# Products of ones into an unread bank of TensorE, a reordered beginning, and the expert map made by partition

**Trace summary.** The page is one execution under the profiler, slowest core; times in us unless marked ns, Lnnn a source line. Parts: engine busy times, 40 slices in busy tenths (PEclk is TensorE's granted clock), DMA queues, the critical chain, the costliest instruction groups (busy, mean ns, idle before and its releaser), DMA issues.

```text
span 1640.5 us, 32641 instructions
## 1 busy us (share of the span) xinstructions
PE 1552.2 (95%) x9600; PEld 1356.0 (83%) x9601; DVE 1165.5 (71%) x2417; ACT 753.0 (46%) x2001; POOL 502.4 (31%) x656
## 2 busy tenths in 40 slices
PE   6899999999999999999999999999983999999994
PEld 5689898988989898988989898988963878778883
DVE  5777776777768777777768677777765856666663
ACT  3455354535355353535445453535442634444442
POOL 2112121112212121122212111221203767666664
PEclk8999999999999999999999999999995999999997
DMA  9111110110111111110110111010304755566654
GB/s 323 33 39 40 45 58 32 45 51 32 45 39 38 45 58 38 38 51 32 45 45 34 49 51 48 29 51 19 102 32 160 204 106 102 104 105 114 114 102 78
DMA packets 71466, 113.77 MB, mean 69 GB/s; under 512 B 8336, under 2 KB 34192, under 8 KB 71440
## 3 DMA queue, kind: packets, MB, share of 16 engines
q0 software_dynamic: 18928, 39.66, 13.4%
q1 hardware_dynamic: 52512, 73.79, 13.3%
HBM read 76.92 MB, written 36.50 MB: 69 GB/s over the span
## 4 chain that ended last, share of the span: by engine, by line
PE 80%; issue 5%; DVE 4%; DMA 3%; POOLq 2%; POOL 2%; ACT 2%; DVEq 0%; ACTq 0%; SPq 0%
PE bank L629 22%; PE bank L630 21%; PE bank L631 21%; PE bank L763 4%; DMA rows_out<-ysb,ids 2%; PE bank L801 2%; PE bank L694 1%; PE bank L693 1%; PE bank L682 1%; PE bank L956 1%; DMA xg<-xn_rows,idg 1%; PE bank L673 1%; PE bank L672 1%; PE bank L792 1%; POOLq L1898 1%
## 5 line engine op out<-in xcount | busy, mean ns | idle before, releaser
L1018 ACT ACTIVATE tT_hi<-bank 128x512 fp32r<-128x512 f32 x256 | 152.4, 596 | 228.6 <-PE bank L763 167.4
L1034 ACT ACTIVATE probs<-probs,negmax 128x128 f32<-128x128 f32 x512 | 199.0, 391 | 98.3 <-DVE negmax L1299 96.8
L1842 POOL TENSOR_TENSOR rotc<-rotc,rots 128x256 f32<-128x256 f32 x64 | 47.2, 738 | 584.6 <-DVE rots L1344 584.6
L1259 DVE TENSOR_TENSOR tT_lo<-bank,tT_hi 128x512 fp32r<-128x512 f32 x256 | 174.1, 687 | 49.2 <-ACT tT_hi L1018 46.9
L629 PE MATMUL bank<-Bo_hi,tT_hi 128*128 128x512 f32 x512 | 205.0, 400 | 0.2 <-DVE tT_lo L1259 0.2
L630 PE MATMUL bank<-Bo_lo,tT_hi 128*128 128x512 f32 x512 | 202.4, 395 | 0.0
L631 PE MATMUL bank<-Bo_hi,tT_lo 128*128 128x512 f32 x512 | 202.1, 395 | 0.0
L1934 POOL DMA_INDIRECT rows_out<-ysb,ids x72 | 127.6, 1772 | 79.1 <-DMA rows_out<-ysb,ids 26.4
L630 PE MATMUL bank<-kvT_lo,q_abs 128*128 128x128 f32 x512 | 141.5, 276 | 0.0
L631 PE MATMUL bank<-kvT_hi,q_abs 128*128 128x128 f32 x512 | 140.7, 275 | 0.0
L1294 DVE SCALAR_TENSOR_TENSOR probs<-bank,rstd,outside 128x512 f32<-128x512 f32 x128 | 95.6, 747 | 52.9 <-PE bank L631 52.9
(11 more groups left out here) (246 smaller groups left out, 4463.2 us busy)
## 6 DMA issues: line engine op xcount, KB each, us to landing
xn<-x_t SPq DMA_DIRECT2D x16, 512.0 KB, 3.6
xin<-x SPq DMA_DIRECT2D x16, 512.0 KB, 4.3
x<-x SPq DMA_DIRECT2D x32, 256.0 KB, 2.5
rows_out<-x SPq DMA_DIRECT2D x32, 256.0 KB, 2.0
xn_rows<-xn SPq DMA_DIRECT2D x32, 256.0 KB, 2.0
wi<-L_ffn_wi SPq DMA_DIRECT2D x16, 512.0 KB, 4.5
xn<-ctx SPq DMA_DIRECT2D x15, 512.0 KB, 3.6
up_r<-W_up SPq DMA_DIRECT2D x4, 1024.0 KB, 13.4
```

Of the source, the lines that this page charges most:

```text
L1018: act.activation(dst, o[:, n0:n1], ACT.Copy).then_inc(hi_done, 1)
L1034: ins = act.activation(probs[:, h, :], probs[:, h, :], ACT.Exp, bias=negmax[:, h:h + 1], accum_out=rowsum[:, h:h + 1])
L1259: ins = dve.tensor_tensor(dst, o[p0:p1, n0:n1], hi_part.bitcast(F32), ALU.subtract)
L1842: pool.tensor_tensor(c_[:, :, 0:h], c_[:, :, 0:h], s_[:, :, h:R], ALU.subtract).then_inc(rot_done, 1)
```

**Old kernel.**

| | us |
|---|---|
| median of 3 timed runs | 1651.88 |
| lowest, highest | 1647.84, 1655.28 |
| the profiled execution's own time | 1642.21 |
| its span | 1640.5 |
| PE busy in the span | 1552.2 (95%) |
| DVE, ACT, POOL busy | 1165.5, 753.0, 502.4 |
| mean granted clock of TensorE (1 is full) | 0.979 |

**Computes.**

```python
# x, ctx: (32, 128, 512); seg_id: (32, 128); 16 heads
xn = layernorm(x)
kv_c = ctx @ W_kvc                      # 128 wide
q_c  = xn @ W_dq                        # 192 wide
q_nope, q_rope = q_c @ W_uq, rope(q_c @ W_qr)
k_nope, v, k_rope = kv_c @ W_uk, kv_c @ W_uv, rope(kv_c @ W_kr)
scores = (q_nope @ k_nope.T + q_rope @ k_rope.T) * scale
good = (k <= seg_id) & (k >= seg_id - 8)
x = x + softmax(where(good, scores, -1e30)) @ v @ W_o
xf = layernorm(x)                       # 4096 rows
top_logits, top_idx = top_k(xf @ w_gate, 2)
w = softmax(top_logits)
for e in range(8):                      # rows sorted by expert
    y_e = (silu(rows_e @ wi_0[e]) * (rows_e @ wi_1[e])) @ wo[e]
return x + sum_k w_k * y_k
```

**Change tried.** There are four parts. (1) A helper issues bfloat16 products of a tile of ones, 128 rows by 512 columns, into a bank that nobody reads, at seven places of PE's order. (2) In the prologue the rope weights are loaded before the first block of up weights and split into halves before the split of queries and keys; the constants and the first mask are made earlier on DVE; two folds change places; and the last wait asks for fewer banks. (3) The map of tiles is made with one tile on each of 128 partitions (8 elements to an operation instead of 608), and PE turns its three columns into rows. (4) The table of constants is narrower.

```diff
-    wa14 wa15 wb12 qa6 wb13 qa7 wb14 wb15""".split()
+    wa14 wa15 wb12 qa6 qa7 wb13 wb14 wb15""".split()
...
# sync
+            load_rope()
             load_up(0)
-            load_rope()
...
# tensor
+            def idle_products(n, k):
+                for _ in range(n):
+                    pe.matmul(ps[k][:, :], ones[:, :], ones[:, :].unsqueeze(1).to_broadcast([P, 4, P]),
+                              start=True, stop=True, skip_group_check=True)
...
# in the last group
+                else:
+                    idle_products(10, 1)
                 turn_out(u, r, g, 1)
...
+                else:
+                    idle_products(6, 1)
                 count_ranks(u, r, g)
...
# beginning
+            pe.wait_ge(consts_ready, 1)
+            idle_products(15, 0)
             latents(u, 0, 0, cT_hi, cT_lo)
...
             fill(u, "wm", ins)
+            idle_products(9, 0)
             wait_drained(pe, u, "wm", 0)
             queries(u, 0, 0)
...
-            for k in U_PRO.end:
+            for i in range(8):
+                wait_drained(pe, U_PRO, f"qa{i}", 0)
+            for k in (2, 3, 4):
                 pe.wait_ge(drained[k], U_PRO.end[k])
...
# between attention and experts
+            idle_products(24, 1)
+            pe.wait_ge(map_made, 1)
+            for k in range(3):
+                ins = pe.matmul(ps[0][0:1, k * P:(k + 1) * P], t_map[:, k:k + 1], ident, start=True, stop=True,
+                                skip_group_check=True)
+            ins.then_inc(map_turned, 1)
             pe.wait_ge(map_ready, 1)
+            idle_products(14, 2)
             turn_tokens(0, 1, 0)
+            idle_products(5, 2)
             turn_tokens(1, 1, 0)
...
# scalar, beginning
-            q_high(u, 0)
-            hi(u, "kvc", 0, flat(kv_hi[:, :, :]), 0, GT)
             act.wait_ge(w_qr, 32)
             act.activation(wqr0_hi[:, :], wqr0_r[:, :], ACT.Copy).then_inc(hi_done, 1)
             act.activation(wqr1_st[:, :], wqr1_r[:, :], ACT.Copy).then_inc(hi_done, 1)
+            q_high(u, 0)
+            hi(u, "kvc", 0, flat(kv_hi[:, :, :]), 0, GT)
...
# vector, beginning
+            dve.memset(ones[:, :], 1.0).then_inc(consts_ready, 1)
...
             latents_low(hs, u, 0)
+            constants()
+            weights_low("wqr0", wqr0_lo[:, :], wqr0_r[:, :], wqr0_hi[:, :]).then_inc(rope_split, 1)
+            weights_low("wqr1", wqr1_st[64:P, :], wqr1_r[64:P, :], wqr1_st[64:P, :]).then_inc(rope_split, 1)
+            mask(0, 0)
             q_low(hs, u, 0)
             keys_low(hs, u, 0, 0)
...
# vector, the map
-            chain(dve.tensor_tensor(t_ge[:, :, :], tile_no.unsqueeze(1).to_broadcast([1, E, AHEAD]),
-                                    by_tile(begins[:, :]), ALU.is_ge))
-            dve.tensor_reduce(t_exp[:, :], by_expert(t_ge), AX_X, ALU.add)
+            chain(dve.tensor_scalar(t_ge[:, :], begins[:, :], tile_no, None, ALU.is_le))
+            dve.tensor_reduce(t_exp[:, :], t_ge[:, :], AX_X, ALU.add)
...
+            dve.tensor_scalar(t_map[:, 2:3], t_map[:, 2:3], float(PADCOL), None, ALU.min).then_inc(map_made, 1)
+            dve.wait_ge(map_turned, 1)
+            for k, to in enumerate((exp_of, wait_of, col_of)):
+                ins = dve.tensor_copy(to[:, :], ps[0][0:1, k * P:k * P + AHEAD])
+            ins.then_inc(map_ready, 1)
```

More of the change, by code:

```diff
@@ L59 @@
 PADCOL = E * SLOTS
-C_ID, C_COS, C_SIN, C_KPOS, C_TOK, C_IOTA8, C_PAD, C_TILE = (int(n) for n in np.cumsum(
-    [0, P, R, R, L + LOOKBACK, 4, 8, 1]))
-C_END = C_TILE + AHEAD
+C_ID, C_COS, C_SIN, C_KPOS, C_TOK, C_IOTA8, C_PAD, C_TILE, C_LANDED, C_END = (int(n) for n in np.cumsum(
+    [0, P, R, R, L + LOOKBACK, 4, 8, 1, 1, 1]))
+assert AHEAD <= P
 def constant_table():
@@ L82, in constant_table @@
     t[:, C_PAD] = T + p
-    t[:, C_TILE:C_END] = np.arange(AHEAD)
+    t[:, C_TILE] = p
+    t[:, C_LANDED] = 8 * (p + p % 2)
     return t, (p[:, None] < p[None, :]).astype(f32)
@@ L137 @@
     qt11 wa5 wa6 wa7 wb4 qa0 wb5 qa1 wb6 wb7 wa8 wa9 wa10 wa11 wb8 qa2 wb9 qa3 wb10 qa4 wb11 qa5 wa12 wa13
-    wa14 wa15 wb12 qa6 wb13 qa7 wb14 wb15""".split()
-PRO_SPLITS = """wkvc ctx x wdq kv qc kvc wqr0 wqr1 wa0 wa1 wa2 wa3 krt wb0 qt00 wb1 qt01 wb2 qt10 wb3 wa4
+    wa14 wa15 wb12 qa6 qa7 wb13 wb14 wb15""".split()
+PRO_SPLITS = """wkvc ctx x wdq kv wqr0 wqr1 qc kvc wa0 wa1 wa2 wa3 krt wb0 qt00 wb1 qt01 wb2 qt10 wb3 wa4
     qt11 wa5 wa6 wa7 wb4 qa0 wb5 qa1 wb6 wb7 wa8 wa9 wa10 wa11 wb8 qa2 wb9 qa3 wb10 qa4 wb11 qa5 wa12 wa13
-    wa14 wa15 wb12 qa6 wb13 qa7 wb14 wb15""".split()
+    wa14 wa15 wb12 qa6 qa7 wb13 wb14 wb15""".split()
 LAST_NAMES = [n for n in BODY_NAMES if n[:2] in OWN_KINDS]
@@ L191, in xattn_moe_program @@
         prefill = sb("prefill", [P, SLOTS, 2], I32)
+        ones = sb("ones", [P, P], BF16)
         ident = cst[:, C_ID:C_ID + P]
@@ L223, in xattn_moe_program @@
         tri = sb("tri", [P, P], BF16)
-        ones = sb("ones", [P, P], BF16)
         qs = sb("qs", [P, B], F32)
@@ L316, in xattn_moe_program @@
         listed = sb("listed", [P, PADCOL + 1, 2], I32)
[L317 to L324, removed]
+        cnt_i = sb("cnt_i", [P, E], I32)
+        cnt_f = sb("cnt_f", [P, E], F32)
+        begins = sb("begins", [P, E], F32)
+        ends = sb("ends", [P, E], F32)
+        t_ge = sb("t_ge", [P, E], F32)
+        t_at = sb("t_at", [P, 2, E], F32)
+        t_exp = sb("t_exp", [P, 1], F32)
+        t_beg = sb("t_beg", [P, 1], F32)
+        t_end = sb("t_end", [P, 1], F32)
+        t_new = sb("t_new", [P, 1], F32)
+        t_map = sb("t_map", [P, 3], F32)
         exp_of = sb("exp_of", [1, AHEAD], I32)
         col_of = sb("col_of", [1, AHEAD], I32)
-        t_new = sb("t_new", [1, AHEAD], F32)
-        t_even = sb("t_even", [1, AHEAD], F32)
         wait_of = sb("wait_of", [1, AHEAD], I32)
@@ L332, in xattn_moe_program @@
         wos = sb("wos", [P, E * WO], F32)
-        t_ge, t_at = (wi[0:1, EARLY * WI + i * E * AHEAD:EARLY * WI + (i + 1) * E * AHEAD].bitcast(F32)
-                      .rearrange("p (e t) -> p e t", e=E) for i in range(2))
         xg = [[sb(f"xg{s}{k}", [P, D], F32) for k in range(2)] for s in range(2)]
@@ L408, in xattn_moe_program @@
         map_step = sem("map_step")
+        map_made = sem("map_made")
+        map_turned = sem("map_turned")
         map_ready = sem("map_ready")
@@ L934, in _ @@
                 fold_up(h)
[L935 to L939, removed]
+            fold_out(12)
+            absorbed_first(6)
+            absorbed_first(7)
+            for h in (13, 14, 15):
+                fold_out(h)
             pe.wait_ge(consts_ready, 3)
             pe.wait_ge(kz_ready, 2)
-            for k in U_PRO.end:
+            for i in range(8):
+                wait_drained(pe, U_PRO, f"qa{i}", 0)
+            for k in (2, 3, 4):
                 pe.wait_ge(drained[k], U_PRO.end[k])
@@ L1195, in _ @@
                 folded_up(h)
[L1196 to L1200, removed]
+            folded_out(12)
+            absorbed(u, 0, 6)
+            absorbed(u, 0, 7)
+            for h in (13, 14, 15):
+                folded_out(h)
             with act.Fori(0, G - 1) as g:
@@ L1495, in constants @@
                 dve.tensor_copy(tri[:, :], tri_r[:, :]).then_inc(consts_ready, 1)
-                dve.memset(ones[:, :], 1.0).then_inc(consts_ready, 1)
                 dve.nop(nofuse=True).then_inc(mask_ready, 2)
@@ L1619, in _ @@
             latents_low(hs, u, 0)
+            constants()
+            weights_low("wqr0", wqr0_lo[:, :], wqr0_r[:, :], wqr0_hi[:, :]).then_inc(rope_split, 1)
+            weights_low("wqr1", wqr1_st[64:P, :], wqr1_r[64:P, :], wqr1_st[64:P, :]).then_inc(rope_split, 1)
+            mask(0, 0)
             q_low(hs, u, 0)
             keys_low(hs, u, 0, 0)
-            weights_low("wqr0", wqr0_lo[:, :], wqr0_r[:, :], wqr0_hi[:, :]).then_inc(rope_split, 1)
-            weights_low("wqr1", wqr1_st[64:P, :], wqr1_r[64:P, :], wqr1_st[64:P, :]).then_inc(rope_split, 1)
             folded_up(0)
@@ L1650, in _ @@
             folded_out(7)
+            stats_in(0)
             for h in (8, 9, 10, 11):
@@ L1655, in _ @@
                 absorbed(hs, u, 0, i)
-            constants()
-            stats_in(0)
-            mask(0, 0)
             mask(0, 1)
@@ L1661, in _ @@
                 folded_up(h)
[L1662 to L1666, removed]
+            folded_out(12)
+            absorbed(hs, u, 0, 6)
+            absorbed(hs, u, 0, 7)
+            for h in (13, 14, 15):
+                folded_out(h)
             dve.wait_ge(spare_st, 16)
@@ L1682, in chain @@
                 dve.wait_ge(map_step, n[0])
-            chain(dve.tensor_scalar(cnt_f[:, :], base[0:1, :], float(P - 1), None, ALU.add))
+            chain(dve.tensor_scalar(cnt_f[:, :], base[:, :], float(P - 1), None, ALU.add))
             chain(dve.tensor_copy(cnt_i[:, :], cnt_f[:, :]))
@@ L1694, in _ @@
                                         ALU.add, ALU.max))
[L1695 to L1701, removed]
```

(30 more changed lines are left out.)

**Outcome.** The kernel now needs 1.0% less time.

The kernel after takes 1633.94 us (median of 4 runs, 1629.5 to 1634.19) where the kernel before, timed with it, takes 1649.86 us (1645.35 to 1655.28). The ratio is 0.9899, with a 95% interval from 0.9867 to 0.9931: faster by about 1%, or 16 us.

A forecast was written before the change was run, and what follows sets the result against it. Body and experts were taken as bound by PE at full clock and unchanged; 7 us at the beginning (10 before the cut) and 4.2 between attention and experts, together 11 off 1651.88, gave about 1640.5 us, range 1632 to 1649.

The forecast's parts named there:

- a clock held by the products of ones: At the beginning: latents, queries and first rotaries at full clock instead of about half give 1.2, 2 and 2 us.
- ended waits: At the beginning: rope weights split while queries run give about 3.5 us, constants and mask made early perhaps 1.5.
- The queries' 2 us: Beginning: the queries' 24 products cost about twice their full-clock price; holding the clock gives about 2 us.
- the rotaries' share: Beginning: the first rotaries, 10 products of 512 columns, cost about twice their full-clock price; holding the clock gives about 2 us.
- The rope weights' wait: Between keys and rotaries PE waits for split rope weights; splitting them while the queries run gives about 3.5 us.
- The constants: Beginning: making constants and mask early takes perhaps 1.5 us off a DVE chain near 60 us.
- The haircut: Beginning: the summed 10 us is counted as 7, since DVE is nearly full from 30 to 40 us.
- Between attention and experts: From the logits to the first experts: clock, map and half-counted experts' gain give 4.2 us in all.
- the transposes and logits at full clock: Ahead of the list: full clock brings the logits from 3.57 to 1.8 us; the transposes ahead give 0.4.
- the map: Ahead of POOL's gathers: made by partition it ends some 5 us sooner, but the list's load limits the gain to 1.3.
- a higher clock for the first experts: First experts: gives up to 1.5 us, counted half because PE has some 5 us without work before gathered rows come.
- The prediction's way to a slower kernel: Beginning: slow products miss the clock and delay latents, queries and first token transposes; reordering only moves DVE work; about 1655 us.

**Why the prediction was right on the whole, and where it was wrong.**

The forecast was 1640.5 us, in a range from 1632 to 1649, with a gain of 11.4 us; measured were 1633.94 us and a gain of 15.9. The direction and the range were right, the central number was 6.6 us too high, and the chief mechanism was misjudged: of the beginning, 5.2 us were forecast from a clock held by the products of ones and 5.0 from ended waits, cut together to 7; its trace shows 12.6 us there, most of it from ended waits. That errors of opposite sign met in one sum is luck, and the range held in part by it.

**The main cause** is the reordered beginning. With every product of ones removed, the kernel still took 1632.5 us beside 1655.09 for the kernel before (ratio 0.9874), and once more on another chip 1636.28 beside 1646.7 (0.9922). Its body began at 61.4 and 63.3 us instead of 73.0: 11.6 and 9.7 of the 12.6 us that the full change gains there in its trace. Of three stops of PE two went away, and one shrank from 3.5 us to 0.7. Counted from the start of the queries, putting back each alone cost, in one trace each:

- the split of the rope weights behind the queries' split: 48.91 us to the body instead of 44.98, so 3.9 us; PE waits 3.6 us for DVE again;
- constants, statistics and masks on DVE between two folds: 49.04 us, so 4.1; PE waits 3.3 us instead of 0.7, and works at a low clock around it (granted 0.76 in those 5 us);
- the last wait on all six banks, with the old order of the last folds: 47.19 us, so 2.2; PE stands idle 1.92 us right ahead of the body.

Together they are 10.2 us of the 11.9 us by which that stretch is shorter (56.86 before, 44.98 after; a second execution of the changed kernel has 45.43). The next 1.6 us are the queries' clock: from their first product to the turning of the keys PE took 4.86 us before and 3.29 after, because thirteen of their 24 products, and the keys' first ones behind them, ran at half clock (0.21 us for a query product instead of 0.12). Whole times do not confirm the single pieces: with the first put back the kernel took 1635.87 us and with the second 1638.3, both beside 1655.09 (ratios 0.9882 and 0.9898), on a chip on which the full change was not timed. With the third it took 1640.34, beside 1632.85 for the full change on the same chip.

**The clock at the beginning** was forecast to give 5.2 us (latents 1.2, queries 2, first rotaries 2), all owed to the products. That step failed in part. The products alone, on the kernel before, started the body 3.8 us earlier, but taking them out of the reordered kernel started it only 1.0 or 2.6 us later. The queries' 2 us were too many: eleven of their 24 products ran at full clock before, and the stretch lost 1.6. Nor was the rotaries' share a gift of the products: before, PE had stood idle 3.4 us ahead of them, and they ran at 0.43 us for 512 columns. Without that stop and with no products they ran at 0.23. With the products and with the stop, the clock granted behind it was 0.57. For the rotaries the order of the work removes the cause of the fall. Ahead of the queries PE still idles 3.66 us without products, and there it is chance: in one execution the clock held, in another it fell, which cost 1.4 us. That is what the products insure at the beginning.

**The rope weights' wait** was forecast at 3.5 us and measured at 3.9. **The constants** were forecast at 1.5 us; putting them back cost 4.1, of which 2.6 are PE's longer wait and the rest the low clock around it. **The last wait** had no term in the sum, though the kernel before shows 1.88 us of PE idle there; it was the omitted part. **The haircut** from 10 to 7 us, taken because DVE is nearly full from 30 to 40 us, was wrong: with the rope weights' split put back the rotaries began 3.6 us later, counted from the queries, and the body 3.9, so nothing was absorbed. DVE's full stretch moves with the rotaries: it is busy 9.45 of 10 us from 30 to 40 before, and 9.8 of 11 us from 24 to 35 after.

**Between attention and experts** the forecast was 4.2 us, and the trace gives 4.2 (16.8 us of lead at the experts' first product less 12.6 at the body's start). The terms differ: 2.2 was forecast for the transposes and logits at full clock and 2.6 measured from the body's start to the rank products (1163.1 and 1160.4 us), of which 2.0 and 1.7 went away with the products of ones in two executions; 1.3 for the map and 1.8 measured (15.1 and 13.3 us from the rank products to POOL's first gather, which now waits for the list and not for the map). Of these 1.8 the forecast 1.3 lie behind the issue of the list's load (5.1 and 3.8 us). The other 0.5 lie ahead of it: POOL's last store into the list takes 1.43 us with the map on one partition (the kernel before, and the same with products of ones added) and 0.96 with the map by partition; why is not shown. 0.7 was forecast for a higher clock at the first experts, and no time came of it. The first gathered rows are transposed in 1.12 us, as slowly as before (1.09), because PE stands idle for 5.86 us after its 14 products end. Behind them the clock was indeed better: the experts' first twelve products took 3.24 us instead of 4.29. But PE then waited for gathered rows and for DVE, and the next block of these products began 9.8 us behind the first in both kernels.

**The products' net worth** is small. Timed on one chip, the changed kernel took 1632.85 us with them and 1636.28 without, 3.4 us; in the first pair of comparisons, each on a chip of its own, they showed none. On the kernel before they came out at a ratio of 0.9972 (0.9935 to 1.0008), which leaves open whether they are worth some us there. The prediction's way to a slower kernel, products that miss the clock and then stand in the way, did occur in two executions: six products of ones took 2.72 us behind logits that took 2.96 and 3.35, and in the second the rank products came as late as with none. It cost what the products gave there and no more.

The Trainium skill, page "TensorE: Matmul & The Clock Gate", section "What's actually happening", states that the observation of PE's activity runs freely and does not start anew with the kernel, so that the moment of the change of clock differs from run to run. On the varying moment the traces agree: in two executions of one and the same kernel without products, the queries' 24 products ran at 0.12 us each throughout in one, and slowed to 0.21 after about ten in the other. That the cause is a freely running observation no run here shows.

**What to carry to other kernels.**

Ask first why an engine waits ahead of a slow stretch. Moving small work of other engines out of two stops of PE bought 3.9 and 4.1 us in the traces here, with the clock behind these stops included, while padding with dead products bought 3.4 of the whole time. Price a moved piece by the wait of the bottleneck that it ends, plus what the clock costs behind it: the same work of DVE cost 4.1 us between two folds and nothing in the query stage. And when a dead product is put ahead of real work, ask what it costs at half clock.

When unchanged stretches vary by several us (the experts took 362.7 to 369.0 us from their first product to their last scaling in these traces), whole times hardly tell a gain of 2 us, and the starts of stages in two traces can, if they are counted from a point right ahead of the change: from the queries to the body the same kernel without products took 44.99 and 46.41 us.

**What the runs showed of the hardware that was not expected.**

A stream of dead products does not hold the clock dependably. Ten products, 0.8 us of idling, four transposes and 0.8 us more of idling led to logits of 1.92 us in four executions and to 2.96 and 3.35 us in two others, with the same code there. Without products they took 3.55.

The profile's granted clock can read 1.00 where the products run at half speed: before, the window from 8 to 12 us says 1.00, and the latents' products of 256 columns follow each other at 0.21 us, where the queries' first ones, at 16.5 us, follow at 0.12.

```profile
8.00:12.00 4.00, 4.00 (x19) 3.85 (x19) 0.00 (x0) 0.00 (x0) 0.00 (x0) 1.00 1.09 376
```

In this row of windows the granted clock is the third number from the end. At the very beginning the spacing of the products tells the clock, and the granted value does not.
